# Mask added to the position biases on GpSimd instead of by one-row products on TensorE

### What does this kernel compute?

```python
q = (layernorm(x) @ Wq.T).reshape(B, T_q, H, D_K)          # B 64, T_q 128, H 16, D_K 16
k = (ctx @ Wk.T).reshape(B, T_k, H, D_K)                    # T_k 128
v = (ctx @ Wv.T).reshape(B, T_k, H, D_K)
scores = jnp.einsum('bqhd,bkhd->bhqk', q, k)
bias = rel_bias[:, rp_bucket]                               # the same for every batch
scores = scores + bias[None]
scores = jnp.where(mask, scores, -1000000000.0)             # mask: one row of 128 keys per batch
attn = jax.nn.softmax(scores, axis=-1)
out = jnp.einsum('bhqk,bkhd->bqhd', attn, v).reshape(B, T_q, H * D_K)
x = x + tanh(g_xattn) * (out @ Wo.T)
x = x + tanh(g_ffn) * expert_ffn(layernorm(x))              # two experts, inner width 1024, relu
```

### Which lines change?

GpSimd adds the mask rows to the position biases, for each batch and each row block of four heads, to a new buffer `NB` in SBUF, interleaved with its other work. VectorE reads `NB` where it read `bias`, and waits for it. The four mask products of each batch on TensorE, their row of ones and TensorE's wait for the mask are gone, and the first score product of each half bank opens it. The mask tile becomes plain f32, and its next load waits for the additions instead of the scores. Left out below are declarations and bitcasts that follow from this.

```diff
...
@@ -137,7 +136,8 @@
         Q = (sb("Q_hi", [P, DC, GT], F32R), sb("Q_lo", [P, DC, GT], F32R))
         K = (sb("K_hi", [P, DC, GB, 2, SEQ], F32R), sb("K_lo", [P, DC, GB, 2, SEQ], F32R))
         V = sb("V", [P, 2, GB, H, 2 * DK])
-        MB = sb("MB", [P, 2, GB, SEQ], F32R)
+        MB = sb("MB", [P, 2, GB, SEQ])
+        NB = sb("NB", [P, GB, NBANK, 4, SEQ])
         T = sb("T", [P, GB, NBANK, 4, SEQ])
         top = sb("top", [P, GB, NBANK, 4])
...
@@ -343,7 +344,7 @@
 
             def load_mask_of(group):
                 g, par, half = group
-                sp.wait_ge(s_done, 2 * g - 2)
+                sp.wait_ge(nb_done, 8 * g - 8)
                 load_mask(g, par)
 
             def load_statistics(group):
...
@@ -441,6 +441,16 @@
                                         top[:, b, j, :].unsqueeze(2).broadcast_to([P, 4, SEQ]), ALU.subtract
                                         ).then_inc(sub_done, 1)
 
+            def masked_bias(group, b, j):
+                g, par, half = group
+                if b == 0 and j == 0:
+                    pool.wait_ge(mask_loaded[par], 16 * (half + 1))
+                if from_group(g, 1):
+                    pool.wait_ge(t_done, 8 * g + 4 * b + j - 7)
+                nc.gpsimd.tensor_tensor(NB[:, b, j, :, :], bias[:, j, :, :],
+                                        MB[:, par, b:b + 1, :].broadcast_to([P, 4, SEQ]), ALU.add
+                                        ).then_inc(nb_done, 1)
+
             def hidden_low(group, n):
                 g, par, half = group
                 pool.wait_ge(h_hi, 4 * g + n + 1)
@@ -456,16 +466,37 @@
                     hidden_low(near[-3], 0)
                 if near[-1]:
                     lower(near[-1], 0, 3)
+                if near[0]:
+                    masked_bias(near[0], 0, 0)
                 if near[-3]:
                     hidden_low(near[-3], 1)
+                if near[0]:
+                    masked_bias(near[0], 0, 1)
+                if near[-3]:
                     second_deviation(near[-3])
                     hidden_low(near[-3], 2)
+                if near[0]:
+                    masked_bias(near[0], 0, 2)
+                if near[-3]:
                     hidden_low(near[-3], 3)
+                if near[0]:
+                    masked_bias(near[0], 0, 3)
                 if near[-1]:
                     lower(near[-1], 1, 0)
+                if near[0]:
+                    masked_bias(near[0], 1, 0)
+                if near[-1]:
                     lower(near[-1], 1, 1)
+                if near[0]:
+                    masked_bias(near[0], 1, 1)
+                if near[-1]:
                     lower(near[-1], 1, 2)
+                if near[0]:
+                    masked_bias(near[0], 1, 2)
+                if near[-1]:
                     lower(near[-1], 1, 3)
+                if near[0]:
+                    masked_bias(near[0], 1, 3)
                 if near[1]:
                     first_deviation(near[1])
                     context_low(near[1])
@@ -475,6 +506,8 @@
                     lower(near[0], 0, 2)
 
             for early in range(-2, LOOP_FROM):
+                if early == 0:
+                    pool.wait_ge(bias_ready, 64)
                 step(0, early)
             with pool.Fori(0, LOOPS) as i:
                 step(i, LOOP_FROM)
@@ -694,9 +727,10 @@
                     dve.wait_ge(rstd1_done, g + 1)
                 if from_group(g, 1):
                     dve.wait_ge(tr_done, k - 7)
+                dve.wait_ge(nb_done, k + 1)
                 nc.vector.scalar_tensor_tensor(
                     out=T[:, b, j, :, :].rearrange("p i k -> p (i k)"), in0=s_bank[j][:, :],
-                    scalar=rstd1[:, par, b:b + 1], in1=bias[:, j, :, :].rearrange("p i k -> p (i k)"),
+                    scalar=rstd1[:, par, b:b + 1], in1=NB[:, b, j, :, :].rearrange("p i k -> p (i k)"),
                     op0=ALU.mult, op1=ALU.add).then_inc(t_done, 1)
 
             def row_maxima(group, b, j):
@@ -1038,7 +1072,6 @@
             def scores(group, b):
                 g, par, half = group
                 if b == 0:
-                    pe.wait_ge(mask_loaded[par], 16 * (half + 1))
                     pe.wait_ge(k_lo, 2 * g + 2)
                     pe.wait_ge(q_lo, g + 1)
                     if from_group(g, 1):
@@ -1046,18 +1079,14 @@
                 else:
                     pe.wait_ge(exp_done, 8 * g + 1)
                     pe.wait_ge(t_done, 8 * g + 4)
-                for j in range(NBANK):
-                    nc.tensor.matmul(s_bank[j][:, :], ones_row[32 * j:32 * j + 1, :],
-                                     MB[32 * j:32 * j + 1, par, b:b + 1, :].broadcast_to([1, 4, SEQ]),
-                                     start=True, stop=False, skip_group_check=True)
                 for c in range(DC):
                     for a, w in PARTS:
                         for j in range(NBANK):
                             rows = slice(32 * j, 32 * j + 32)
                             last = nc.tensor.matmul(
                                 s_bank[j][:, c * 256:(c + 1) * 256], Q[a][rows, c, b * SEQ:(b + 1) * SEQ],
-                                K[w][rows, c, b, :, :].rearrange("p o k -> p (o k)"), start=False,
-                                stop=(c == DC - 1 and (a, w) == (0, 0)), skip_group_check=True)
+                                K[w][rows, c, b, :, :].rearrange("p o k -> p (o k)"),
+                                start=((a, w) == PARTS[0]), stop=((a, w) == (0, 0)))
                 last.then_inc(s_done, 1)
 
             def transpose_scores(group, b, j):
```

More of the change, by code:

```diff
@@ L100, in flamingo_layer @@
         mean_neg = sb("mean_neg", [P, P])
-        ones_row = sb("ones_row", [P, P], F32R)
         gates = sb("gates", [P, 4])
@@ L123, in flamingo_layer @@
         mask_u8 = sb("mask_u8", [NBATCH, SEQ], U8)
-        mask_big = sb("mask_big", [NBATCH, SEQ], F32R)
+        mask_big = sb("mask_big", [NBATCH, SEQ])
         one_hot_sb = sb("one_hot_sb", [NBUCKET, 2 * SEQ])
@@ L236, in flamingo_layer @@
         sub_done = sem("sub_done")
+        nb_done = sem("nb_done")
         tr_done = sem("tr_done")
@@ L290, in _ @@
             sp.wait_ge(mask_conv, 1)
-            sp.dma_start(mask_scratch, mask_big[:, :].bitcast(F32)).then_inc(mask_stored, 16)
+            sp.dma_start(mask_scratch, mask_big[:, :]).then_inc(mask_stored, 16)
             sp.dma_start(XS[:, 1, :, :], x_v[1]).then_inc(x_loaded[1], 16)
             def load_mask(g, par):
-                sp.dma_start(MB[:, par, :, :].rearrange("p b k -> p (b k)").bitcast(F32),
+                sp.dma_start(MB[:, par, :, :].rearrange("p b k -> p (b k)"),
                              mask_v[bass.ds(g, 1), :].broadcast_to([P, GT])).then_inc(mask_loaded[par], 16)
@@ L398, in _ @@
             nc.gpsimd.memset(eps_col[:, :], EPS).then_inc(const_ready, 1)
-            nc.gpsimd.memset(ones_row[:, :].bitcast(F32), 1.0).then_inc(const_ready, 1)
             nc.gpsimd.memset(V[:, :, :, :, :], 1.0).then_inc(const_ready, 1)
-            pool.wait_ge(const_ready, 6)
+            pool.wait_ge(const_ready, 5)
             nc.gpsimd.affine_select(out=ident[:, :], in_=ident[:, :], compare_op=ALU.is_equal, fill=0.0,
```

### Where does the old version spend its time?

The page is one execution under the profiler, slowest core; times in us unless marked ns, Lnnn a source line. Parts: engine busy times, 40 slices in busy tenths (PEclk is TensorE's granted clock), DMA queues, the critical chain, the costliest instruction groups (busy, mean ns, idle before and its releaser), DMA issues.

```text
span 1105.0 us, 27942 instructions
## 1 busy us (share of the span) xinstructions
PE 1014.0 (92%) x10466; PEld 900.4 (81%) x10466; DVE 735.2 (67%) x1445; ACT 563.0 (51%) x1000; POOL 566.1 (51%) x587
## 2 busy tenths in 40 slices
PE   3675899999999999999999999999999999999986
PEld 2354788888888888888888888898888888888876
DVE  2457677667677776667777766676777766766732
ACT  2032455555555655556556555555465555555443
POOL 2223555556565555555654555555555555656422
PEclk9596899999999999999999999999999999999999
DMA  7201111110111111111111111111111111100000
GB/s 206 81 20 53 35 54 54 39 54 27 50 52 43 52 52 38 52 38 38 52 43 52 52 44 46 48 27 52 46 49 52 52 39 54 35 25 12 11 21 18
DMA packets 54671, 51.64 MB, mean 47 GB/s; under 512 B 4962, under 2 KB 54242, under 8 KB 54626
## 3 DMA queue, kind: packets, MB, share of 16 engines
q1 hardware_dynamic: 53762, 51.01, 15.0%
q10 hardware_dynamic: 864, 0.00, 0.0%
HBM read 42.56 MB, written 8.44 MB: 46 GB/s over the span
## 4 chain that ended last, share of the span: by engine, by line
PE 81%; DVE 8%; ACT 5%; issue 3%; DMA 1%; SPq 1%; POOL 0%; DVEq 0%; POOLq 0%; ACTq 0%
PE y L1169 17%; PE i L1145 16%; PE s L1073 9%; PE i L986 4%; PE s L1057 4%; PE i L1157 4%; PE i L996 4%; PE y L986 4%; PE y L996 3%; PE y L1005 3%; PE o L1086 3%; PE y L1121 3%; PE s L1050 3%; PE o L1095 2%; DVE X L760 2%
## 5 line engine op out<-in xcount | busy, mean ns | idle before, releaser
L440 POOL TENSOR_TENSOR T<-T,top 128x512 f32<-128x512 f32 x256 | 266.2, 1050 | 190.8 <-DVE top L706 190.8
L447 POOL TENSOR_TENSOR H_lo<-hf,H_hi 128x512 fp32r<-128x512 f32 x128 | 165.2, 1290 | 141.3 <-ACT H_hi L585 141.2
L697 DVE SCALAR_TENSOR_TENSOR T<-s,rstd,bias 128x512 f32<-128x512 f32 x256 | 187.1, 742 | 10.5 <-PE s L1057 8.6
L706 DVE TENSOR_REDUCE top<-T 128x4 f32<-128x512 f32 x256 | 171.1, 680 | 3.1
L531 ACT ACTIVATE PT<-s 128x512 f32<-128x512 f32 x256 | 149.5, 598 | 42.5 <-PE s L1073 42.4
L1073 PE MATMUL s<-ident,T 128*128 128x128 f32 x1024 | 153.7, 279 | 4.4 <-POOL T L440 4.4
L777 DVE SCALAR_TENSOR_TENSOR hf<-r,val,i 128x512 f32<-128x512 f32 x128 | 95.4, 745 | 88.5 <-ACT i L576 88.5
L1169 PE MATMUL y<-wf_hi,H_lo 128*128 128x256 f32 x512 | 152.5, 298 | 1.6 <-POOL H_lo L447 1.5
L1145 PE MATMUL i<-XT_lo,wi_hi 128*128 128x256 f32 x512 | 146.1, 285 | 0.3
L1145 PE MATMUL i<-XT_hi,wi_hi 128*128 128x256 f32 x512 | 143.4, 280 | 0.0
L1145 PE MATMUL i<-XT_hi,wi_lo 128*128 128x256 f32 x512 | 143.4, 280 | 0.0
(11 more groups left out here) (143 smaller groups left out, 2367.5 us busy)
## 6 DMA issues: line engine op xcount, KB each, us to landing
CT<-ctx_t SPq DMA_DIRECT2D x32, 256.0 KB, 2.8
XL<-x_t SPq DMA_DIRECT2D x32, 256.0 KB, 2.7
XS<-x SPq DMA_DIRECT2D x32, 256.0 KB, 3.0
X<-x SPq DMA_DIRECT2D x32, 256.0 KB, 3.4
out<-X SPq DMA_DIRECT2D x32, 256.0 KB, 2.2
MB<-mask_scratch SPq DMA_DIRECT2D x32, 128.0 KB, 3.0
bias<-bias_scratch SPq DMA_DIRECT2D x4, 256.0 KB, 4.1
ffn_stage<-wi_t SPq DMA_DIRECT2D x1, 1024.0 KB, 5.0
```

The lines of the kernel that those rows point to most:

```text
L440: nc.gpsimd.tensor_tensor(T[:, b, j, :, :], T[:, b, j, :, :], top[:, b, j, :].unsqueeze(2).broadcast_to([P, 4, SEQ]), ALU.subtract).then_i ...
L447: nc.gpsimd.tensor_tensor(HS[1][:, 2 * n:2 * n + 2, :], hf[:, n % 2, :].rearrange("p (f t) -> p f t", f=2), HS[0][:, 2 * n:2 * n + 2, :].b ...
L697: nc.vector.scalar_tensor_tensor(out=T[:, b, j, :, :].rearrange("p i k -> p (i k)"), in0=s_bank[j][:, :], scalar=rstd1[:, par, b:b + 1], i ...
L706: nc.vector.tensor_reduce(top[:, b, j, :], T[:, b, j, :, :], AX_X, ALU.max).then_inc(top_done, 1)
```

### How fast was the old version?

| what | value |
|---|---|
| time of the kernel, median of three | 1103.87 us |
| profiled execution, its own time | 1106.67 us |
| its span | 1105.0 us |
| TensorE busy with products | 1014.0 us, 92% |
| VectorE busy | 735.2 us, 67% |
| ScalarE busy | 563.0 us, 51% |
| GpSimd busy | 566.1 us, 51% |
| mean granted clock of TensorE | 0.972 |
| chain that ended last | PE 81%, DVE 8%, ACT 5%, issue 3% |

### What happened to the run time?

Slower: a run takes 13.1% more time than it did.

The changed kernel took 1247.48 us (median of four runs, 1243.15 to 1253.49), where the kernel before took 1103.96 us in the same comparison: 1.131 times as long, with a 95% interval of 1.126 to 1.136. The range of the prediction ended at 1225 us.

What follows compares the result with a forecast made beforehand. TensorE was taken to bound the kernel. Per group, 7.3 us of additions less 1.1 idle and 2.8 slack stall it 3.4 us; less 0.68 is 2.7, taken as 2.8; times 29 groups, 81 us: 1185 us, between 1148 and 1225.

Steps and rivals of the forecast that it cites:

- TensorE bounds the kernel: Whole kernel: TensorE is busy 92% of the span and holds 81% of the chain of waits.
- GpSimd's 51% busy time says nothing about its queue: GpSimd is busy only 51%, but its queue is in order, with seven of eight additions in one stretch.
- The stretch, its idle time and its slack: GpSimd, first low part to last lowered block: 12.1 us; 1.1 idle and 2.8 slack swallow part of 7.3 us.
- An addition takes 1.04 us: GpSimd's 128x512 additions cost 1.04 us each, like its subtractions; seven in the stretch give 7.3 us more per group.
- the alternative, with 4.5 us per group: GpSimd's additions at 1.29 us each, as with two full operands: a group would grow by 4.5 us.
- The mask products on TensorE give back 0.68 us per group: TensorE loses four mask products per batch, 0.34 us: 0.68 us per group, about 22 us in all.
- 29 groups: Some 29 of the 32 groups run in full overlap, each growing by 2.8 us: 81 us.
- The prediction's other step: VectorE's adds are hardly gated by the GpSimd additions they read, as these are made a group ahead.
- The rival: GpSimd's stretch starts earlier or additions fill idle time, TensorE doesn't stall: 1082 us; chance of faster 0.07.

### Why the prediction named the right cause and too small a loss

The change made the kernel 143.5 us slower, 1247.5 us against 1104.0 us. The cause is where the additions stand. TensorE takes two kinds of results from GpSimd's in-order queue, the low parts of the hidden layer and the lowered score blocks (row maximum subtracted), and it took the last low part 0.05 us and the last lowered block 2.8 us after they were ready. Seven of the eight additions of a group stand between the first low part and the last lowered block. That stretch of the queue grew from 12.13 to 19.61 us per group, and TensorE waited. With all eight additions of the same length moved to places where GpSimd sat idle, the kernel took 1103.7 us against 1107.2 us for the kernel before on the same chip. A group took 31.21 us then, and 31.22 us with neither mask products nor additions. So the extra work, a busier GpSimd, and VectorE reading another buffer cost nothing in a group; only the places did.

- **TensorE bounds the kernel, and GpSimd's 51% busy time says nothing about its queue.** Right, though VectorE's queue held TensorE back as well (below). After the change GpSimd is busy only 70% and leads the chain with 55%.
- **The stretch, its idle time and its slack.** Right in the main. The prediction let 1.1 us of idle time and the 2.8 us that the last lowered block had lain ready swallow part of the additions. After the change the block's transposes start 0.14 us after it is ready, so 2.6 us of slack were used. Some 2.5 us of stall were to come at the last two low parts; TensorE waited 0.61, 1.19 and 0.83 us at the last three, 2.6 us together. With four additions left among the low parts of the hidden layer, which had 0.05 us of slack, the kernel took 1186 us; with four left among the lowered blocks, which had 2.8 us, it took 1131 us; the kernel before took 1106 us beside them.
- **An addition takes 1.04 us, as the row-maximum subtraction of the same size.** This step failed, and it is the larger part of the miss. The addition took 1.29 us, with starts 1.24 us apart. The subtraction's second operand is one value per row of 128, repeated; the addition's is a row of 128 read for each head. The prediction had seen 1.29 us for operations with two full operands and gave it only as the alternative, with 4.5 us per group. It took 2.8 instead of 2.7 us because starts are a little closer than durations, but that points the other way: with starts 1.00 us apart the sum is 2.4 us. Seven times 1.24 us less 1.1 and 2.8 are 4.8 us of stall, where 3.4 were forecast. The size was confirmed by a run: with a column repeated along the keys as second operand, and the same places and waits, the addition took 1.04 us, a group 34.36 us instead of 36.17, and the kernel 1196.6 us, inside the range of the prediction. The Trainium skill ("GPSIMD Engine Reference", section 3.1) gives a two-input add (`tensor_tensor`) on GpSimd about 2.6 cycles per element at 1.2 GHz: an estimate of 1.11 us for 512 elements. The trace agrees with it for neither operand: the mask row took 1.29 us, with starts 1.24 us apart, and the repeated column 1.04 us.
- **The mask products on TensorE give back 0.68 us per group, 22 us in all.** This step failed too. With those products taken away alone, and no additions, a group took 31.22 us instead of 31.43 and the kernel 0.991 times as long (0.987 to 0.995), where 22 us would be 0.980. Two things were wrong with it. TensorE had 0.23 us less to do at each of the two places and not 0.34, since the first score products take 0.22 us to the next start when no mask product is ahead of them, instead of 0.12. And soon after each place TensorE waits for a result of VectorE, whose queue runs nearly without a gap from the results that TensorE gave it earlier. One stretch of that queue, from the low part of the transposed input to that of the inner product, took 4.01 us with the products and 4.01 us without, and 0.08 us came through there, at the second batch. At the first batch nothing came through in one group, where TensorE's wait for VectorE grew from 0.29 to 0.53 us, and all of it came through in the next. TensorE was busy 97% of the time in the middle of the run and was still not the only engine that set the pace.
- **29 groups.** The measured total is 30.3 times the growth of a group. At the forecast growth of 2.8 us this is 4 us, the smallest of the misses.

The sum with the measured terms is 4.8 us of stall less 0.2 us, 4.6 us per group, and over 30 groups 138 us of the 143.5 measured. The prediction's other step, that the vector adds are hardly held up by the additions they read, was right: VectorE sat idle 7.7 us in all before them after the change and 10.5 us before it, and none of it is put down to GpSimd. The rival, that additions fill idle time and TensorE never stalls, for 1082 us, fell: TensorE's idle time before the products and transposes that read GpSimd's results was 75.4 and 50.9 us. Even with the additions moved to idle time the kernel took 1103.7 us, as the 22 us weren't there to be gained.

### What carries over to other kernels?

Work for a half-idle engine with an in-order queue must be placed by the queue's idle gaps and by when each result ahead and behind it is taken: the same 256 additions cost 143 us in one order and, in a group's time, nothing in another. Price an operation by a row with the same kinds of operands, not only the same shape. And time taken from the busiest engine counts only as far as that engine doesn't meet another one's full queue right after it.

### What did the runs show of the hardware?

- On GpSimd the access pattern of the second operand changes the time of a 128x512 f32 addition: 1.04 us with one value per row repeated 128 times, 1.29 us with a row of 128 values read four times. Both wrote plain f32, so the 1.29 us of the low parts isn't due to their rounded output type alone.
- TensorE's first score products took 0.22 us to the next start with no mask products ahead of them, and 0.12 us with them, so of the 0.34 us between the start of the mask products and that of the next only 0.23 us were gained when they went.
- GpSimd at 70 to 80% busy didn't slow VectorE's work in the groups: its bias add took 742 ns on average (187.1 us in 256) before and 744 ns after, and its row maxima 680 ns in both. But in the set-up, four small VectorE subtractions of 128x64 with two SBUF inputs went from 0.21 to 0.22 us each to between 1.17 and 1.30 us each, while GpSimd ran four additions; each took about as long as one addition. With the additions of 1.04 us, those with a repeated column, they took 0.94 to 1.08 us. Before, then after:

```profile
89.11 0.63 DVE L854 TENSOR_TENSOR la_lo<-la_raw,la_hi 128x64 fp32r<-128x64 f32 x4
```

```profile
90.57 5.36 POOL L450 TENSOR_TENSOR NB<-bias,MB 128x512 f32<-128x512 f32 x4
...
91.19 4.83 DVE L888 TENSOR_TENSOR la_lo<-la_raw,la_hi 128x64 fp32r<-128x64 f32 x4
```

The Trainium skill ("SBUF — State Buffer", "Who interferes with whom") says that a VectorE instruction with two SBUF inputs contends with a GpSimd instruction that reads SBUF, and one with at most one such input, outside the 2-port modes, does not. The bias add reads PSUM and one SBUF tile and the row maxima one SBUF tile, and the trace agrees: neither was slower, and the subtractions with two SBUF inputs were.
